# Token tower on one core: batch-norm statistics and lagged turns in attention, array halves and paired sequences in the experts

### What is the reference?

```python
# token layer: position embedding, column-normalised, averaged over equal earlier tokens
pe = pe / max(norm(pe, axis=tokens), 1e-12);  h = A_in^T @ (pe @ W_in.T) + b_oah
# attention on the layer norm of h: 4 heads of 64, softmax over all 128 tokens
h = h + softmax(q @ k.T / 8) @ v @ w_out.T + b_out
# experts on xn = layernorm(h) * gamma + beta: 8 experts, the best two weighted
w_full = two best of softmax(xn @ Wr + br), zero elsewhere
h = h + sum_e w_full[e] * (gelu(xn @ W1[e] + b1[e]) @ W2[e] + b2[e])      # W1 64x128, W2 128x64
```

### What does the change do?

In attention the layer norm before the keys is computed on DVE with `bn_stats` and `bn_aggr` per sequence; the bias is added in the same DVE instruction that divides by the count, and the POOL instructions for bias, centring and squaring go. `normalise` moves from the end of a DVE step to the start of the next. On PE and ACT one `turn` (transposes of the softmax) and three `weigh` of a group move into the next step, and on DVE all four `divide`. The relation of the next group is built earlier in the step.

In the experts the first layer holds two experts on the two halves of the 128 partitions, with three matmuls each (`w1_hi*xhi`, `w1_lo*xhi`, `w1_hi*xlo`) of 64 rows, into four PSUM banks. Two pairs of experts are issued in a row, then two second-layer sequences in a row. The transpose of the routing weights now stands before the third and fourth pair; before, it stood after the third sequence. The logits use the unsplit fp32 input. The residual with the bias becomes a ninth column of `prod`, and `mix_sum` over nine columns writes the output, without POOL's last addition.

```diff
 # PE, attention step
-                if live(a - 1):
-                    weigh(4 * a - 2, 2, opp, a - 1)
-                    weigh(4 * a - 1, 3, opp, a - 1)
+                if live(a - 1):
+                    turn(4 * a - 1, 1)
+                    weigh(4 * a - 3, 1, opp, a - 1)
                 if live(k - 1):
                     turn_normalised(k - 1, opp, live(k))
...
                     project(k, par)
+                    weigh(4 * a - 2, 2, opp, a - 1)
                     turn(4 * a, 0)
-                    turn(4 * a + 1, 1)
                     keys(k - 1, opp, live(k))
                     dots(2 * a + 1, 2, par, a)
+                    turn(4 * a + 1, 1)
...
+                    weigh(4 * a - 1, 3, opp, a - 1)
+                    values(k - 1, opp)
                     weigh(4 * a, 0, par, a)
-                    weigh(4 * a + 1, 1, par, a)
-                    values(k - 1, opp)
                     turn(4 * a + 2, 0)
-                    turn(4 * a + 3, 1)
 # PE, experts
+            def first_layer(g, p, r):
+                n = GB * g + p
+                if p == 0:
+                    pe.wait_ge(b_xs, g + 1)
+                ge(pe, b_gelu, 2 * n - 2)
+                banks = L[2 * (p % 2):2 * (p % 2) + 2]
+                for w, x, first, last in ((w1_hi, xhi, True, False), (w1_lo, xhi, False, False), (w1_hi, xlo, False, True)):
+                    for d, half in enumerate(HALVES):
+                        done = pe.matmul(banks[d][:], w[half:half + C, p, :], x[r][half:half + C, :], start=first, stop=last)
+                done.then_inc(bpe_l1, 1)
...
-                            pe.matmul(L[e % 2][:], w1_hi[:, e, :], xs2[par][:], start=True, stop=False)
-                            pe.matmul(L[e % 2][:], w1_lo[:, e, :], xs2[par][:], start=False, stop=True).then_inc(bpe_l1, 1)
...
+                    first_layer(k - 2, 0, par)
+                    first_layer(k - 2, 1, par)
+                    turn_x(k - 1, opp)
+                    second_layer(k - 3, 0, opp)
+                    second_layer(k - 3, 1, opp)
+                    logits(k - 1, opp)
+                    pe.wait_ge(b_w, k - 1)
+                    ge(pe, b_xT, k if live(k - 1) else 0)
+                    pe.transpose(Wb[0:GB * E, 256:256 + T], wfull[par][:], ident[:]).then_inc(bpe_wT, 1)
+                    first_layer(k - 2, 2, par)
+                    first_layer(k - 2, 3, par)
+                    second_layer(k - 3, 2, opp)
+                    second_layer(k - 3, 3, opp)
+                    pe.wait_ge(b_wT, k - 1)
+                    pe.matmul(Wb[:, 0:GB * C], wT[par][:], b2_diag[:], start=True, stop=True).then_inc(bpe_yb, 1)
 # DVE, attention
-                dve.tensor_tensor(h0[par][:], M[0][:, 0:GB * C].rearrange("p (b c) -> p b c", b=GB),
-                                  rcnt[par][:].unsqueeze(2).broadcast_to([T, GB, C]), ALU.mult).then_inc(s_h0, 1)
+                for b in range(GB):
+                    last = dve.scalar_tensor_tensor(hcur[par][:, b, :], M[0][:, b * C:b * C + C], rcnt[par][:, b:b + 1],
+                                                    b_oah_bc[:], ALU.mult, ALU.add)
+                last.then_inc(s_h, 1)
...
+                    last = dve.bn_stats(halves[par][:, b, :], hcur[par][:, b, :])
...
+                    last = dve.bn_aggr(moments[par][:, b, :], halves[par][:, b, :])
...
+                for b in range(GB):
+                    last = dve.tensor_scalar(xn[par][:, b], hcur[par][:, b, :].unsqueeze(1).broadcast_to([T, 2, C]),
+                                             moments[par][:, b, 0:1], rstd[par][:, b:b + 1], ALU.subtract, ALU.mult)
 # the new order of a DVE step in attention
+ normalise(k-1), divide(4a-4), relation(k+1), own_mass(k), maxima(2a, 0), scale_gathered(k), maxima(2a, 1),
+ average(k), statistics(k), divide(4a-3), aggregate(k), deviation(k), divide(4a-2), maxima(2a+1, 0 and 1), divide(4a-1)
 # DVE, experts: order unchanged but for route_logits_sum, which goes
-                dve.tensor_reduce(moe[r][:, b, :], prod[q][:], AX.X, ALU.add) \
-                   .then_inc(b_moe, 1)
+                dve.tensor_reduce(yout[r][:, b, :], prod[r][:, b], AX.X, ALU.add).then_inc(b_final, 1)
 # POOL
-                    pool.tensor_tensor(yout[opp][:], moe[opp][:], base[opp][:], ALU.add).then_inc(b_final, 1)
```

More of the change, by code:

```diff
@@ L105, in build_program @@
         n_w = sb("n_w", [128, HEADS * C])
-        w1_f = sb("w1_f", [128, E, H])
-        w1_hi = sb("w1_hi", [128, E, H], F32R)
-        w1_lo = sb("w1_lo", [128, E, H], F32R)
+        w1_f = sb("w1_f", [128, E // 2, H])
+        w1_hi = sb("w1_hi", [128, E // 2, H], F32R)
+        w1_lo = sb("w1_lo", [128, E // 2, H], F32R)
         b1_sb = sb("b1_sb", [H, E])
@@ L111, in build_program @@
         b2_diag = sb("b2_diag", [GB * E, GB * C])
-        wr_f = sb("wr_f", [128, E])
-        wr_split = sb("wr_split", [128, 2, E], F32R)
+        wr_f = sb("wr_f", [C, E])
         br_bc = sb("br_bc", [128, E])
@@ L132, in build_program @@
         rcnt = ring("rcnt", [T, GB])
-        h0 = ring("h0", [T, GB, C])
         hcur = ring("hcur", [T, GB, C])
@@ L141, in build_program @@
         rstd = ring("rstd", [T, GB])
+        halves = ring("halves", [T, GB, 6])
+        moments = ring("moments", [T, GB, 2])
         xn = ring("xn", [T, GB, 2, C])
@@ L155, in build_program @@
         xT = ring("xT", [128, GT])
-        xs2 = ring("xs2", [128, GT], F32R)
-        lg_part = sb("lg_part", [T, GB, E])
+        xhi = ring("xhi", [128, GT], F32R)
+        xlo = ring("xlo", [128, GT], F32R)
         lg = ring("lg", [T, GB, E])
@@ L177, in build_program @@
         hT = ring("hT", [H, E, GT])
-        base = ring("base", [T, GB, C])
-        prod = ring("prod", [T, C, E])
-        moe = ring("moe", [T, GB, C])
+        prod = ring("prod", [T, GB, C, E + 1])
         yout = ring("yout", [T, GB, C])
@@ L201, in build_program @@
         s_rows = [sem("rows_a"), sem("rows_b")]
[L203 to L206, removed]
+        (s_rel, pe_n2, s_n2, s_n2g, s_rn, pe_p1, s_p1s, pe_o1, s_cnt, s_rcnt, s_h, s_halves, s_moments, s_var, s_rstd, s_xn, s_base_h) = (
+            sem(f"a_{n}") for n in ("rel", "pe_n2", "n2", "n2g", "rn", "pe_p1", "p1s", "pe_o1", "cnt", "rcnt", "h", "halves",
+                                    "moments", "var", "rstd", "xn", "base_h"))
         (pe_d, s_xt, pe_z, s_z, pe_u, s_u02, s_u13) = (
@@ L218, in build_program @@
                                     "pe_yb", "base"))
-        (bpe_l1, b_gelu, bpe_y, b_prod, b_moe, b_final) = (
-            sem(f"b_{n}") for n in ("pe_l1", "gelu", "pe_y", "prod", "moe", "out"))
+        (bpe_l1, b_gelu, bpe_y, b_prod, b_final) = (
+            sem(f"b_{n}") for n in ("pe_l1", "gelu", "pe_y", "prod", "out"))
         s_heads2, s_maskg = sem("a_heads2"), sem("a_maskg")
-        b_whalf, b_lg_part = sem("b_whalf"), sem("b_lg_part")
+        b_whalf = sem("b_whalf")
         s_store = [sem("store_a"), sem("store_b")]
@@ L230, in build_program @@
         HALVES = (0, 64)
-        FFN_LOADED = 16 * (11 + GB)
-        L, Y, Dp, Lg, Wb = S, O, M[1], M[0], PT[0]
+        FFN_LOADED = 16 * (10 + GB)
+        L, Y, Dp, Lg, Wb = (S[0], S[1], PT[0], PT[1]), O, M[1], M[0], M[1]
         def steps(step, first, end):
@@ L295, in store @@
             def store(k, par):
-                ge(sp, b_final, k + 1)
+                ge(sp, b_final, 4 * (k + 1))
                 sp.dma_start(out[bass.ds(k * GB, GB)].rearrange("b t c -> t b c"), yout[par][:]) \
@@ L372, in step @@
                     pool.tensor_tensor(rn[par][:], n2g[par][:], minus_half[:, 0:GB // 2], ALU.pow).then_inc(s_rn, 1)
+                if live(k + 1):
+                    mask_columns(k + 1, 1 - par)
                 if live(a - 1):
@@ L403, in step @@
                                        b_out_bc[:].unsqueeze(1).broadcast_to([T, GB, C]), ALU.add).then_inc(s_base_h, 1)
+                if live(a - 1):
+                    add_pair(2 * (a - 1) + 1, (a - 1) * GB + 2, 1)
             def expert_step(k, par):
@@ L506, in turn_x @@
                 ge(pe, b_xT, g)
+                ge(pe, b_base, g - 1)
                 for i in range(GB):
@@ L516, in logits @@
                     pe.wait_ge(s_w1, 2)
-                pe.wait_ge(b_xs, g + 1)
+                pe.wait_ge(b_xT, g + 1)
                 ge(pe, b_lg, g)
                 for i in range(GB):
-                    last = pe.matmul(Lg[:, i * 2 * E:(i + 1) * 2 * E], xs2[r][:, i * T:i * T + T], wr_split[:],
+                    last = pe.matmul(Lg[:, i * E:(i + 1) * E], xT[r][0:C, i * T:i * T + T], wr_f[:],
                                      start=True, stop=True)
@@ L540, in gather @@
                 ge(pe, s_u02, k - 1)
-                ge(pe, s_h0, k)
+                ge(pe, s_h, k)
                 for b in range(GB):
@@ L573, in keys @@
                 if ahead:
-                    ge(pe, s_h0, g + 2)
+                    ge(pe, s_h, g + 2)
                 for p, half in enumerate(HALVES):
```

(186 more changed lines are left out.)

54 lines of the change are left out of this document (10 added, 44 removed).

### What does the profiler show before the change?

The page is one execution under the profiler, slowest core; times in us unless marked ns, Lnnn a source line. Parts: engine busy times, 40 slices in busy tenths (PEclk is TensorE's granted clock), DMA queues, the critical chain, the costliest instruction groups (busy, mean ns, idle before and its releaser), DMA issues. The chain is left out here.

```text
span 788.7 us, 28827 instructions
## 1 busy us (share of the span) xinstructions
PE 687.4 (87%) x9463; PEld 514.0 (65%) x9463; DVE 639.0 (81%) x1849; ACT 482.2 (61%) x1155; POOL 396.7 (50%) x725
## 2 busy tenths in 40 slices
PE   2498888888878888888888699999999999999997
PEld 2366666666656666566666577777777777777775
DVE  2577877787878777777876689999999999999987
ACT  0067666666767676767677765565655655556562
POOL 1456565656565656556566544444444444444431
PEclk9999999999999999999999999999999999999999
DMA  6211111111212111111100000000000000000000
GB/s 132 81 50 50 47 43 47 43 54 37 58 36 56 38 52 38 51 42 47 46 2 2 2 8 15 7 13 13 13 13 13 13 13 13 13 7 13 13 14 23
DMA packets 45871, 25.12 MB, mean 32 GB/s; under 512 B 23954, under 2 KB 41746, under 8 KB 45842
## 3 DMA queue, kind: packets, MB, share of 16 engines
q1 hardware_dynamic: 42914, 23.93, 11.8%
q10 hardware_dynamic: 2928, 0.81, 0.6%
HBM read 20.37 MB, written 4.36 MB: 31 GB/s over the span
## 5 line engine op out<-in xcount | busy, mean ns | idle before, releaser
L771 ACT ACTIVATE hT<-psS,b_sb 128x512 f32<-128x512 f32 x256 | 168.2, 683 | 130.4 <-PE psS L637 130.2
L699 ACT ACTIVATE prob<-psS,nmax 128x128 f32<-128x128 f32 x512 | 142.3, 375 | 109.4 <-DVE nmax L840 109.1
L648 PEld LDWEIGHTS psO<-w_sb,hT 128*64 128x64 f32 x4096 | 129.7, 138 | 40.0 <-issue 27.5
L648 PE MATMUL psO<-w_sb,hT 128*64 128x64 f32 x4096 | 147.1, 225 | 0.2 <-DVE prod L937 0.2
L636 PE MATMUL psS<-xs,w_hi 128*128 128x512 f32 x256 | 114.0, 445 | 2.2 <-ACT hT L771 1.3
L484 PE MATMUL psT<-ident,prob 128*128 128x128 f32 x512 | 74.9, 286 | 35.0 <-ACT prob L699 34.2
L637 PE MATMUL psS<-xs,w_lo 128*128 128x512 f32 x256 | 101.0, 395 | 0.0
L484 PEld LDWEIGHTS psT<-ident,prob 128*128 128x128 f32 x512 | 53.6, 140 | 59.7 <-ACT prob L699 52.9
L937 DVE TENSOR_TENSOR prod<-psO,wfull 128x512 f32<-128x512 f32 x128 | 88.0, 687 | 5.4 <-PE psO L648 2.9
L840 DVE TENSOR_REDUCE nmax<-psS 128x4 f32<-128x512 f32 x128 | 85.1, 685 | 5.4 <-PE psS L475 3.2
L946 DVE TENSOR_REDUCE moe<-prod 128x64 f32<-128x512 f32 x128 | 87.5, 683 | 0.3
(11 more groups left out here) (131 smaller groups left out, 1236.8 us busy)
## 6 DMA issues: line engine op xcount, KB each, us to landing
pe_rows<-table SPq DMA_DIRECT2D x128, 80.0 KB, 1.9
ids<-x_ids SPq DMA_DIRECT2D x32, 256.0 KB, 3.2
out<-yout SPq DMA_DIRECT2D x32, 128.0 KB, 2.0
w_f<-w ACTq DMA_DIRECT2D x2, 256.0 KB
qkv<-w_qkv SPq DMA_DIRECT2D x2, 192.0 KB, 3.7
w_sb<-w ACTq DMA_DIRECT2D x1, 256.0 KB
table<-emb_tab SPq DMA_DIRECT2D x1, 160.0 KB, 4.4
x_int<-x_ids SPq DMA_DIRECT2D x1, 64.0 KB, 1.8
```

The lines of the kernel that those rows point to most:

```text
L648: last = pe.matmul(Y[b % 2][t:t + 64].rearrange("p (c e) -> p e c", e=E)[:, e, :], hT[opp][:, e, b * T + t:b * T + t + 64], w2_sb[:, e, :] ...
L699: last = act.activation(prob[q][:, 2 * p + r, :], S[r][:, (2 * q + p) * T:(2 * q + p + 1) * T], ACT.Exp, bias=nmax[r][:, q, p:p + 1])
L771: act.activation(hT[par][:, e, :], L[e % 2][:], ACT.Gelu, bias=b1_sb[:, e:e + 1]).then_inc(b_gelu, 1)
```

### How fast was the old version?

| | before |
|---|---|
| time, median of 3 runs (lowest to highest) | 790.63 us (790.6 to 792.07) |
| profiled execution, own time / span | 790.43 / 788.7 us |
| PE, DVE, ACT, POOL busy over the span | 87%, 81%, 61%, 50% |
| 200 to 380 us (attention): PE, DVE, ACT busy of 180 us | 149.63, 138.83, 124.22 us |
| 600 to 700 us (experts): PE, DVE, ACT busy of 100 us | 100.00, 94.56, 57.83 us |
| granted PE clock in both stretches | 1.00 |
| start of the scaling of the gathered rows (L1021) in two successive attention steps | 261.92, 274.89 us |
| start of the transpose of the routing weights (L657) in two successive expert steps | 600.18, 610.57 us |
| DVE, one hot row of the routing: first (L901) and second (L929), same shape, mean | 573, 192 ns |

### What was expected?

Attention was to be bound by DVE nearly without a stall, the experts by a loop through the routing weights, PE and DVE both idling. 790.6 - 33 + 42 gave about 799 us; predicted 798, between 773 and 822.

### Faster or slower?

New time over old: 1.148, so slower.

The changed kernel takes 908.67 us (median of 4 runs, 906.32 to 909.63) against 791.31 us before in the same runs: a ratio of 1.148 with a 95% interval of 1.145 to 1.151, 117 us slower. Its attention part is shorter and its expert part much longer.

A forecast was written before the change was run, and what follows sets the result against it.

The forecast's parts named there:

- the term of attention: Attention steps: stalls removed, DVE nearly without a stall at about 11.9 us, 1.05 us less a step, 33 us over some 31 steps.
- The loop through the weights: Expert step: waiting for the routing weights closes a loop of 11.8 us, 1.4 more a step, 42 us over some 30 steps.
- hot row to third mix: Expert step, from the end of DVE's second hot row through POOL's wfull and PE to the third mix: some 3.85 us.
- the way back: Expert step, from DVE's third mix to the end of the second hot row: 8.72 us before, taken as 7.95.
- DVE's wait for `rstd`: Attention step: DVE's 1.70 us of waiting for POOL's rstd would go.
- PE's wait for `p1s`: Attention step: PE's 1.01 us of waiting for p1s would go.
- DVE's extra work: Attention step: more, shorter DVE instructions would cost about 0.5 us a step, estimated from rows of similar size.
- The passes on the halves: Experts' first layer: a pair needs three passes in place of four, 0.23 us apart; PE loses about 0.9 us of work.
- the first hot row: Expert step on DVE: without POOL's last addition slowing it, this row would be 0.38 us shorter.

### Why the prediction had the direction right and the size wrong

The main cause of the 117 us is the place of one PE instruction. In the expert step the transpose of the routing weights was put ahead of the third and fourth pair of the first layer and of the third and fourth sequence of the second. The weights come late in DVE's step, and DVE's third mix, its product with the third sequence's result, needs that sequence, so PE waits for DVE and POOL, and DVE then for PE, in every step. With that transpose alone moved behind the third sequence the kernel took 787.43 us in place of 908.67, 121 us less.

The forecast was 798 us: 33 us off in attention, 42 us on in the experts for one loop through the routing weights. Two terms of the experts were missing, a second loop and the fall of PE's clock, and the term of attention was over twice too large.

- **The loop through the weights was foreseen with its size.** It was put at 11.8 us a step, from the end of the hot row to the third mix and DVE's work back to the hot row. With the bias result in a PSUM bank of its own this loop stands alone, and there a step at the full clock was 11.87 us long. The two parts miss a little in opposite directions: hot row to third mix was put at 3.85 us and took 4.13, the way back at 7.95 and took 7.74, so the closeness of the sum is in part luck. In the changed kernel this loop shows as DVE's wait of 2.38 us ahead of the third mix.
- **A second loop was missed.** The prediction has no term for PE's input transposes. The change puts the bias result into their PSUM bank and adds a wait (`ge(pe, b_base, g - 1)`), so they wait for DVE's residual sum, which comes last but one in its step: PE waits 1.31 us, and DVE's next first mix 1.25 us. With both loops the step at the full clock, held there by spare matmuls, is 13.17 us, 1.30 more; over 29 steps that is 38 us. With the transpose of the weights moved, so that only this loop is left, it costs 1.0 us a step (10.70 against 9.69 with both loops gone).
- **The clock was missed.** The prediction said that PE and DVE would both idle and then priced PE's work at the full clock. While PE stands 2.2 and 1.3 us in a step of 13 us, the granted clock fell to a mean of 0.86; a step at 0.88 took 14.59 us, one at 0.99 took 13.13. With spare matmuls in the same waits the clock was 1.00 and the kernel took 867.26 us: the clock is 41 us. It works on the critical path, since the passes and sequences behind each wait are what DVE waits for (2.94 us in place of 2.08 for two sequences). The Trainium skill, "TensorE: Matmul & The Clock Gate", section "What's actually happening", says that a monitor sets PE's clock by how busy PE has been, with 1.2 GHz as the default; the run with spare matmuls agrees, 1.00 against 0.86.
- **Attention was right in direction, over twice too large.** 33 us were forecast; alone the attention part saves 14 us. DVE's wait for `rstd` went, as forecast, but PE's wait for `p1s` only halved. The step fell from 12.89 us (mean) to 12.30, not to 11.9. The term that failed is DVE's extra work: it was taken as 0.5 us a step; from the busy shares it is 1.05 (138.83 of 180 us at 12.89 a step is 9.94, 160.81 of 180 at 12.30 is 10.99). The largest growth is in the four normalising instructions, which take 2.13 us in place of the one of 1.28 us. All their 128 by their line, shortest, median and longest in ns, and what POOL does in the step in which the four run from 271.31 to 273.44 us:

```profile
L1045 DVE TENSOR_SCALAR xn<-hcur,moments,rstd x128: 331/615/772, 27.4 to 407.3; 128x128 f32<-128x128 f32 x128
...
271.15 0.73 POOL L382 TENSOR_TENSOR resid<-hcur,b_out_bc 128x256 f32 x1
...
271.84 0.73 POOL L328 TENSOR_TENSOR heads<-onorm 128x256 f32<-128x256 f32 x1
...
272.65 0.46 POOL L332 TENSOR_TENSOR attn<-heads 128x128 f32<-128x128 f32 x1
```

The median is almost twice the shortest, and the trace ties the difference to POOL. In 36 of the 128 a POOL instruction ran beside them for at most 0.14 us or not at all, and they took 331 to 343 ns. The other 92 ran beside one for 0.30 us or more; they took 387 to 772 ns, and every one of them ended 78 to 87 ns after a POOL instruction had ended. Three undisturbed ones in a row took 0.85 us, so four would take about 1.1 us, an estimate. The Trainium skill, "SBUF — State Buffer", section "SBUF: two separate sides", says that DVE and GpSimd share a port pair, and that where a DVE instruction needs it, whichever of the two starts first holds it for the whole instruction. The ends 78 to 87 ns behind POOL's agree with that; whether these DVE instructions need the pair, and that POOL is the cause, no run shows, since none took away the POOL work beside them.

- **The passes on the halves came out as forecast.** A pair takes three passes 0.23 us apart in place of four. Without the two loops the expert step is 9.69 us against 10.39 before, and the kernel then took 755.83 us, 4.5% less than before. Attention's 14 us and 0.70 us of 29 steps, 20 us, make 34 of those 35.5 us. How much of the 0.70 us is the halves' is not shown: the other edits of the expert step are in it. One of them was foreseen well: with POOL's last addition gone, the first hot row was taken to be 0.38 us shorter, and it fell from 573 to 190 ns.

Per expert step the account, in this order, is: 9.69 us without the loops, 2.18 for the weights (11.87), 1.30 for the residual sum on top (13.17), 1.45 for the clock (14.62). Against the 10.39 us of before, over 29 steps, the weights' loop costs 43 us, as forecast, the second loop 38 and the clock 42; with attention's 14 us off that is 109 of the 117 us, and the first and last expert steps hold most of the rest.

### What carries over to other kernels?

When work is reordered in in-order programs, follow each wait that moves, and each one that sharing a buffer adds, around the whole step: from its producer through the waiting engine back to that producer. A loop that closes within one step adds its latencies to every step, however idle the engines are; the cure is a place later in the program, or a buffer of its own. Where PE will stand in such a loop, price its work behind the wait at the lower clock too.

### What did the runs show of the hardware?

- The mean clock does not follow PE's busy share alone. In the kernel with only the weights' loop (bias result in its own bank) PE was busy 83.57 us of 100 at a clock of 0.88; in the attention of the kernel before, 149.63 of 180 us (83%) at 1.00. In that attention stage (200 to 380 us) no wait of PE is longer than 1.11 us; with the weights' loop (500 to 700 us) they reach 2.57 us. With the transpose of the weights moved, PE's waits in that stretch were 1.01 us at the most and the clock 1.00. What decides stays open.
- Spare matmuls in PE's waits made the kernel faster: 867.26 us in place of 908.67.
- A DVE instruction of 128x32 elements, the first hot row, took 573 ns on average in the kernel before, where POOL's last addition ran beside it in every step between 480 and 740 us, and 190 ns in the changed kernel, which has no such addition. With the attention part alone, which keeps POOL's addition, it took 607 ns between 480 and 740 us.
- `bn_stats` of 64 values took 214 ns and `bn_aggr` 155 ns on average in attention, four of each 0.61 and 0.37 us from first start to last end.
